# Second attention on 64-row halves: both lanes' scores beside each other, half transposes, three shared pairs of banks

## The chip, the cores and the metric

One Trainium2 chip, all 8 cores. Each core computes two of the 16 sequences and nothing of the others; there is no exchange between cores. The metric is the device time in microseconds of the slowest core, the median of several runs.

## The reference

The input is x of (16, 512, 128). Four layers follow, each with a layer norm ahead of it and a residual behind it:

```
x = x + attn_a(layernorm(x))   # causal, 16 heads of 64, with its own residual, scale 1/8
x = x + ffn(layernorm(x))      # 8 experts of 128x128, two chosen per token, gates normalised
x = x + attn_b(layernorm(x))   # 16 heads of 8, q, k, v and output with biases, scale 8**-0.5,
                               # scores * exp(-alpha*|i-j|) ahead of the softmax, no mask
x = x + ffn(layernorm(x))      # the same experts again
```

The change lies in attn_b. For one sequence it has 16 heads, and for each head scores of 512 x 512 with only 8 features to sum over. Everything is float32; the scores of attn_b are made from a high and a low half of q and k, so that four products (high and low of q with high and low of k) add up to one.

## The kernel before, in words

A core's two sequences are its two lanes, `l` = 0 and 1. Every engine runs the same list of slots (`run`, line 310): lane 1 is `OFFSET` = 4 slots behind lane 0, and a slot does one step of each lane. The order on each engine is written out by hand, and the engines meet only through counted semaphores.

A unit is the scores of one head for one tile of 128 queries against all 512 keys: 64 units a lane in each attention. The heads of attn_b come in four quads of four heads. For a quad, SyncE stacks the features (`stack`, lines 364 to 377): 32 features of the quad (four heads of 8) are copied four times, below each other, into 128 rows, each copy with another pairing of the high and low halves of q and k. Four transfers do it, each of 32 rows from SBUF to SBUF. GpSimd makes one padded copy of the keys for each head of the quad (`pad_keys`, 417 to 429): the stacked keys times a column of `head_rows`, which is zero outside the head's rows. With these zeros one matmul over all 128 rows gives the scores of one head, with all four products in it.

A unit of attn_b then goes this way, one step in each line:
- TensorE: scores, one 128-row matmul of 512 columns into a bank of PSUM (line 1275).
- VectorE: scores times the decay, into SBUF, with the maximum of each row (947).
- GpSimd: maximum less this, in place (447).
- TensorE, three slots later: four transposes of 128 x 128 into a bank (1286).
- ScalarE, one slot later: exponential of the bank into SBUF (616).
- TensorE: for every eight units of a lane, the products of values and probabilities, 32 matmuls into the lane's bank `O` (1250). Every second time the finished quad is copied by ScalarE (604), turned by TensorE (1258) and normalised by VectorE (926 and 929).

On TensorE a lane's step in a slot is: scores of unit n, transposes of unit n - 3, then products or a turned quad where they are due, and then the other lane's step. PSUM has eight banks. Six are three pairs, `duo`, of which lane 0 uses the first and lane 1 the second of each pair (`R[l]`); the other two are `O[0]` and `O[1]`. In attn_b each lane turns through its own three banks: scores in `R[l][2n % 3]`, transposes in `R[l][(2n+1) % 3]`.

The first attention, attn_a, does not work that way. There a step of both lanes is one step (`both_a`): the scores of the two lanes are matmuls of 64 rows, lane 0's on one half of TensorE's rows and lane 1's on the other (1179), and a transpose of 128 x 128 is two of 64 rows (1198), each writing the bank of its half. The three pairs of banks turn for both lanes together.

Of the kernel before, what the change touches and what calls it, by code (L numbers as in the profile page):

```python
# [17 lines left out]
BATCH, SEQ, DIM = 16, 512, 128  # L18
SEQS = BATCH // CORES
P = 128  # L20
# [19 lines left out]
ROW = 32  # L40
# [40 lines left out]
PAD_AT = [11, 13, 15, 17]  # L81
# [25 lines left out]
def hybrid_kernel(nc, x, wq_t, wk_t, wv, wo, bwq_t, bbq, bwk_t, bbk, bwv_t, bbv, bwo_t, bbo, alpha,  # L107
# [5 lines left out]
    with ctx:  # L113
# [22 lines left out]
        head_rows = sb("head_rows", [P, QUAD])  # L136
# [153 lines left out]
        def scores_bank(l, stage, n):  # L290
            at = n + OFFSET * l if stage == A else n
            return R[l][2 * at % len(R[l])]

        def turned_bank(l, m):
            return R[l][(2 * (m + LAG[B]) + 1) % len(R[l])]

        def turned_halves(l, m, blocks):

            at = m + LAG[A] + OFFSET * l
            return duo[(2 * at + 1) % len(duo)][:, :, HALF * l:HALF * l + HALF_P * blocks]  # L300
# [5 lines left out]
        def turned_before(l, at):  # L306

            return min(max(at - OFFSET * l - LAG[A], 0), UNITS)

        def run(head_a, unit_a, tail_a, head_b, unit_b, tail_b, both_a=None):  # L310
# [17 lines left out]
            for t in range(LANE_SLOTS + OFFSET * (SEQS - 1)):  # L328
                at = [t - OFFSET * l for l in LANES]
                if both_a and all(0 <= x < TAIL_A_AT for x in at):  # L330
                    both_a(at)
                else:
                    for l in LANES:
                        slot(l, at[l])

        @block.sync
        def _(sp):
# [26 lines left out]
            def stack(l, g):  # L364

                feats = slice(ROW * g, ROW * g + ROW)
# [26 lines left out]
        def _(pool):  # L393
# [23 lines left out]
            def pad_keys(l, g, hh):  # L417

                if (g, hh) == (0, 0):
                    pool.wait_ge(l_const, 16 * 4)  # L420
                pool.wait_ge(stacked[l][g], REPS * 16)
                head = QUAD * g + hh
                if head >= K_SLOTS:

                    quad, place = (head - K_SLOTS) // QUAD, (head - K_SLOTS) % QUAD
                    pool.wait_ge(sb_done[l], 2 * GROUP * quad + GROUP + 2 * place + 2)
# [982 lines left out]
```

## Time and profile before

| | |
|---|---|
| time, median of 3 runs | 411.73 us (410.74 to 411.91) |
| profiled execution | 409.15 us, span 407.1 us on the slowest core (404.1 to 407.1) |
| TensorE matmul busy | 361.5 us, 89% of the span |
| ScalarE busy | 267.2 us, 66% |
| VectorE busy | 250.8 us, 62% |
| GpSimd busy | 194.3 us, 48% |
| chain that ended last | TensorE 73%, issue 10%, VectorE 8%, ScalarE 5% |
| largest line of the chain | line 1286, the transposes of attn_b, 14%; line 1275, its scores, 8% |

The shares of the span are averages over stages that differ much. Attn_a runs from about 25 to 190 us, the first experts to about 228, the units of attn_b from 242 to 369, and the second experts to the end. In the rows below, PE is TensorE, PEld its loads of weights, DVE VectorE, ACT ScalarE, POOL GpSimd and SP SyncE. A row of a timeline gives the start and the time from the start of the first to the end of the last of the instructions that it joins; matmuls overlap, so that one that takes 0.48 us can be followed by the next after 0.24.

### The profile page before, as it was taken

The page shows a single profiled execution, that of the slowest core. Times are in us where ns is not written, and L with a number is a line of the kernel's source. Part 1 is how long each engine was busy: PE and PEld are TensorE (multiplying, and loading weights), DVE is VectorE, ACT ScalarE, POOL GpSimd, SP SyncE. Part 2 cuts the span into 40 slices and gives each one's busy share as a digit, 9 for nine tenths or more (in the row PEclk, how much of TensorE's full clock was granted, in tenths as well). Part 3 has the DMA queues.
Part 4 walks back from the last instruction along what each step waited for, and adds up shares of the span by engine and source line. Part 5 has one row for each costly group of instructions (what it writes and reads, how often), then busy time and mean ns, then how long its engine had stood idle before and what let it go on. Part 6 is the DMA issues. An engine that isn't in the chain of part 4 may idle for free.

```text
span 407.1 us, 9724 instructions; the slowest of 8 cores (404.1 to 407.1 us)
## 1 busy us (share of the span) xinstructions
PE 361.5 (89%) x3188; PEld 275.0 (68%) x3188; DVE 250.8 (62%) x997; ACT 267.2 (66%) x692; POOL 194.3 (48%) x315
## 2 busy tenths in 40 slices
PE   1497898899889988999999848999999999997996
PEld 1365666666566655657988626877877887875885
DVE  1875755655565555431477868776776786754784
ACT  2258998999999999973048314765675675663364
POOL 2614444444443345431000539998798799560000
PEclk9998999999999999989999997999999999999899
DMA  7610000000000000000000057022000000000001
GB/s 197 192 42 2 2 1 2 2 2 2 1 2 2 3 2 2 0 3 2 0 2 1 2 119 174 20 53 54 0 3 2 2 2 2 1 2 2 1 2 52
DMA packets 10993, 9.72 MB, mean 24 GB/s; under 512 B 2336, under 2 KB 8384, under 8 KB 10944
## 3 DMA queue, kind: packets, MB, share of 16 engines
q1 hardware_dynamic: 9600, 8.25, 8.0%
q10 hardware_dynamic: 1344, 0.85, 0.7%
q8 instruction: 26, 0.43, 0.5%
q14 instruction: 23, 0.19, 0.2%
HBM read 4.38 MB, written 0.52 MB: 12 GB/s over the span
## 4 chain that ended last, share of the span: by engine, by line
PE 73%; issue 10%; DVE 8%; ACT 5%; DMA 2%; POOL 1%; SPq 0%; DVEq 0%; ACTq 0%; POOLq 0%
PE R L1286 14%; PE R L1275 8%; PE O L1250 7%; PE O L1151 7%; PE R L1179 6%; PE R L1198 5%; PE O L1041 5%; PE O L1042 3%; PE O L1043 3%; PE R L1237 3%; DMA tokens<-in 2%; PE R L1041 2%; PE O L1081 2%; ACT units L579 2%; PE R L1043 2%
## 5 line engine op out<-in xcount | busy, mean ns | idle before, releaser
L438 POOL TENSOR_SCALAR units<-units,inverse_sum 128x128 f32<-128x128 f32 (+3 forms) x128 | 66.4, 533 | 99.1 <-DVE inverse_sum L859 98.8
L616 ACT ACTIVATE probs_t<-R 128x512 f32<-128x512 f32 x128 | 75.4, 600 | 52.3 <-PE R L1286 46.7
L947 DVE CUSTOM_DVE_ANT_0 units<-R,decay 128x512 f32<-128x512 f32 x128 | 85.7, 691 | 34.6 <-issue 29.7
L870 DVE CUSTOM_DVE_ANT_0 units<-R,causal 128x128 f32<-128x128 f32 (+3 forms) x128 | 57.9, 485 | 62.7 <-issue 30.1
L447 POOL TENSOR_SCALAR units<-units,max_b 128x512 f32<-128x512 f32 x128 | 87.0, 694 | 16.4 <-DVE max_b L947 16.1
L1286 PE MATMUL R<-ident,units 128*128 128x128 f32 x512 | 77.8, 276 | 1.7 <-DVE max_b L947 1.6
L579 ACT ACTIVATE units<-units,neg_max 128x128 f32<-128x128 f32 (+3 forms) x128 | 72.6, 574 | 5.5 <-DVE neg_max L870 5.4
L1286 PEld LDWEIGHTS R<-ident,units 128*128 128x128 f32 x512 | 63.4, 142 | 12.4 <-issue 4.5
L1275 PE MATMUL R<-k_pad,parts 128*128 128x512 f32 x128 | 62.1, 492 | 4.7 <-POOL k_pad L428 4.6
L566 ACT ACTIVATE probs_t<-R 128x128 f32<-128x128 f32 (+3 forms) x128 | 49.3, 443 | 5.1 <-PE R L1198 4.9
L1179 PE MATMUL R<-k_pad,parts 64*128 64x384 f32 (+3 forms) x384 | 49.0, 349 | 0.6 <-ACT probs_t L566 0.5
L1198 PE MATMUL R<-ident,units 64*128 64x64 f32 x640 | 34.1, 229 | 12.7 <-DVE neg_max L870 10.2
L1198 PEld LDWEIGHTS R<-ident,units 64*128 64x128 f32 x640 | 28.9, 140 | 21.5 <-issue 14.8
L1151 PE MATMUL O<-probs_t,tokens 128*64 128x512 f32 (+3 forms) x256 | 39.4, 451 | 1.6 <-issue 1.6
L1179 PEld LDWEIGHTS R<-k_pad,parts 64*128 64x128 f32 x384 | 31.3, 190 | 11.3 <-issue 7.5
L403 POOL TENSOR_TENSOR rstd<-var_eps,minus_half 128x4 f32<-128x4 f32 x8 | 8.2, 1026 | 63.6 <-DVE var_eps L752 63.6
L1151 PEld LDWEIGHTS O<-probs_t,tokens 128*64 128x64 f32 x256 | 18.1, 140 | 20.8 <-issue 17.0
L1275 PEld LDWEIGHTS R<-k_pad,parts 128*128 128x128 f32 x128 | 24.6, 195 | 11.0 <-issue 10.1
L1250 PE MATMUL O<-probs_t,heads_a 128*32 128x256 f32 x512 | 30.9, 382 | 0.0
L579 ACT ACTIVATION_READ_ACCUMULATOR units<-units,neg_max 128x1 f32 x128 | 26.9, 210 | 0.0
L428 POOL TENSOR_SCALAR k_pad<-parts,head_rows 128x512 fp32r<-128x512 f32 x32 | 22.0, 688 | 6.3 <-DMA parts<-heads_a 6.3
L1250 PEld LDWEIGHTS O<-probs_t,heads_a 128*32 128x32 f32 x512 | 15.0, 110 | 10.9 <-issue 2.7
(141 smaller groups left out, 549.4 us busy)
## 6 DMA issues: line engine op xcount, KB each, us to landing
parts<-heads_a SPq DMA_DIRECT2D x32, 128.0 KB, 2.4
heads_a<-in SPq DMA_DIRECT2D x2, 512.0 KB, 9.4
tokens<-in SPq DMA_DIRECT2D x2, 256.0 KB, 6.3
probs_t<-in ACTq DMA_DIRECT2D x2, 256.0 KB, 5.7
probs_t<-in SPq DMA_DIRECT2D x2, 256.0 KB, 8.7
wo_sb<-in SPq DMA_DIRECT2D x1, 512.0 KB, 12.6
out<-tokens SPq DMA_DIRECT2D x4, 128.0 KB, 1.9
decay<-in SPq DMA_DIRECT2D x1, 448.0 KB, 5.4
```

The source lines that it names most:

```text
L438: nc.gpsimd.tensor_scalar(probs_a[l][:, m % P_SLOTS[A], 0:cols], probs_a[l][:, m % P_SLOTS[A], 0:cols], inverse_sum[l][:, m:m + 1], 1.0, A ...
L447: nc.gpsimd.tensor_scalar(logits_b[l][:, m % P_SLOTS[B], :], logits_b[l][:, m % P_SLOTS[B], :], -1.0, max_b[l][:, m:m + 1], ALU.mult, ALU. ...
L579: nc.scalar.activation(probs_a[l][:, e % P_SLOTS[A], 0:cols], probs_a[l][:, e % P_SLOTS[A], 0:cols], ACT.Exp, scale=-1.0, bias=neg_max[l][ ...
L616: nc.scalar.activation(probs_tb[l][:, t // 2 % PT_SLOTS_B, :, P * (i % 2):P * (i % 2) + P], turned_bank(l, t)[:, :].rearrange("p (j q) -> ...
L870: nc.vector.tensor_tensor_reduce(out=probs_a[l][:, n % P_SLOTS[A], 0:cols], in0=scores_bank(l, A, n)[:, 0:cols], in1=causal[:, SEQ - cols: ...
L947: nc.vector.tensor_tensor_reduce(out=logits_b[l][:, e % P_SLOTS[B], :], in0=scores_bank(l, B, e)[:, :], in1=decay[:, first:first + SEQ], s ...
L1151: mm = nc.tensor.matmul(O[l][DK * hh:DK * hh + DK, P * j:SEQ], v_a[l][:, j, DK * (h % V_HEADS):DK * (h % V_HEADS) + DK], probs_t[l][:, h % ...
L1179: mm = nc.tensor.matmul(scores_bank(l, A, n)[:, 0:cols], q[rows, slot, queries], k[rows, slot, 0:cols], start=(which == 0), stop=(which == 2))
L1198: mm = nc.tensor.transpose(to[:, half, HALF_P * j:HALF_P * j + HALF_P], of[rows, P * j:P * j + P], ident[rows, rows])
L1250: mm = nc.tensor.matmul(O[l][ROW * hh:ROW * hh + ROW, HALF * half:HALF * half + HALF], v_b[l][:, j, QUAD * g + hh:QUAD * g + hh + 2, :].re ...
L1275: nc.tensor.matmul(scores_bank(l, B, n)[:, :], q_stack[l][:, g, P * i:P * i + P], k_pad[l][:, (QUAD * g + hh) % K_SLOTS, :], start=True, s ...
L1286: mm = nc.tensor.transpose(turned_bank(l, m)[:, P * j:P * j + P], logits_b[l][:, m % P_SLOTS[B], P * j:P * j + P], ident[:, :])
```

## The change

Scores of attn_b become matmuls of 64 rows. `stack` lays a quad out in two halves of 64 rows, each with four copies of the 16 features of two heads, in eight transfers of 16 rows instead of four of 32. `pair_rows`, the sum of two columns of `head_rows` that VectorE adds up once during attn_a, keeps the first or the second head of both halves, so that a quad has two padded copies of keys instead of four, each for two heads. Lane 0 and lane 1 are four slots apart, which is two heads, so that their scores always lie in different halves, and `scores_b` issues them next to each other. Transposes are halves of 64 rows, as in attn_a. The three pairs of banks turn for both lanes together, and `O` stays. `both_b` is the step of both lanes: scores of both, transposes of both, then products and turned quads. In ScalarE each exponential waits for the transposes of both lanes. In the tail, the turn of a lane's heads waits for the other lane's last exponential.

```
-PAD_AT = [11, 13, 15, 17]
+PAD_AT = [10, 12]
...
+        def turned_halves(l, stage, m, blocks):
+
+            at = m + LAG[stage] + OFFSET * l
             return duo[(2 * at + 1) % len(duo)][:, :, HALF * l:HALF * l + HALF_P * blocks]
...
-                    sp.wait_ge(k_padded[l], QUAD * (g - 1))
+                    sp.wait_ge(k_padded[l], 2 * (g - 1))
                 k_place = QUADS + g % 2
-                for r in range(REPS):
-                    rows, q_half, k_half = slice(ROW * r, ROW * r + ROW), r // 2, 2 + r % 2
-                    sp.dma_start(parts[l][rows, g:k_place + 1:k_place - g, :].bitcast(f32),
-                                 qk_parts[l][feats, q_half:k_half + 1:k_half - q_half, :]).then_inc(stacked[l][g], 16)
+                for two in range(2):
+                    feats = slice(ROW * g + 2 * HD * two, ROW * g + 2 * HD * two + 2 * HD)
+                    for r in range(REPS):
+                        first, q_half, k_half = HALF_P * two + 2 * HD * r, r // 2, 2 + r % 2
+                        sp.dma_start(parts[l][first:first + 2 * HD, g:k_place + 1:k_place - g, :].bitcast(f32),
+                                     qk_parts[l][feats, q_half:k_half + 1:k_half - q_half, :]).then_inc(stacked[l][g], 16)
...
+            def exponentiate_turned(l, n, other):
+
+                t = n - LAG[B] - 1
                 if 0 <= t < UNITS:
                     i = unit_b(t)[2]
                     act.wait_ge(tb_done[l], t + 1)
+                    if 0 <= other - LAG[B] - 1 < UNITS:
+                        act.wait_ge(tb_done[1 - l], other - LAG[B])
...
+                nc.vector.tensor_tensor(pair_rows[:, :], head_rows[:, 0:2], head_rows[:, 2:4], ALU.add).then_inc(alpha_ready, 1)
...
+            def scores_b(units):
...
+                    turned = [turned_before(x, at - 1, B) for x in LANES]
+                    if turned[0] == 0:
+                        if n >= len(duo):
+                            pe.wait_ge(decayed[l], n - len(duo) + 1)
+                    else:
+                        for x in LANES:
+                            if turned[x] and (len(units) == 1 or x == l):
+                                pe.wait_ge(ptb_ready[x], turned[x])
+                for l, n in units:
+                    g, hh, i = unit_b(n)
+                    rows = slice(HALF_P * (hh // 2), HALF_P * (hh // 2) + HALF_P)
+                    nc.tensor.matmul(scores_bank(l, n)[:, :], q_stack[l][rows, g, P * i:P * i + P], k_pad[l][rows, (2 * g + hh % 2) % K_SLOTS, :],
                                      start=True, stop=True).then_inc(sb_done[l], 1)
+
+            def turn_b(l, n, at, others):
+
+                m = n - LAG[B]
+                pe.wait_ge(shifted[l], m + 1)
+
+                for x in others:
+                    if m == 0 and x != l:
+                        pe.wait_ge(qkb_plain[x], 2)
+                    if scored_before(x, at) > scored_before(x, at - 1):
+                        pe.wait_ge(decayed[x], scored_before(x, at))
+                    elif turned_before(x, at - 2, B):
+                        pe.wait_ge(ptb_ready[x], turned_before(x, at - 2, B))
+                to, of = turned_halves(l, B, m, TILES), logits_b[l][:, m % P_SLOTS[B], :]
+                for j in range(TILES):
+                    for half in range(2):
+                        rows = slice(HALF_P * half, HALF_P * half + HALF_P)
+                        mm = nc.tensor.transpose(to[:, half, HALF_P * j:HALF_P * j + HALF_P], of[rows, P * j:P * j + P], ident[rows, rows])
+                mm.then_inc(tb_done[l], 1)
...
+            def both_b(n):
+                scores_b([(l, n[l]) for l in LANES if n[l] < UNITS])
+                turn_lanes_b(dict(enumerate(n)), n[0])
+                for l in LANES:
+                    rest_b(l, n[l])
+
             def turn_heads_b(l):
 
                 pe.wait_ge(hb_ready[l], QUADS)
+                pe.wait_ge(ptb_ready[1 - l], UNITS)
```

## Rows read from the trace of the kernel before

**Rows 1.** Stretches: length, busy PE, PEld, DVE, ACT, POOL; granted clock, DMA, GB/s.

```profile
120.00:150.00 30.00, 27.38 (x278) 19.28 (x280) 15.47 (x75) 27.57 (x84) 12.43 (x24) 1.00 0.01 2
150.00:180.00 30.00, 27.62 (x290) 18.91 (x288) 15.61 (x79) 28.33 (x87) 13.27 (x26) 0.96 0.01 2
...
246.00:248.00 2.00, 2.00 (x10) 1.82 (x10) 0.78 (x3) 0.60 (x1) 2.00 (x4) 0.50 0.63 144
...
260.00:280.00 20.00, 19.97 (x191) 15.82 (x184) 14.27 (x43) 12.78 (x22) 19.64 (x30) 1.00 0.12 28
```

**Rows 2.** Chain of waits in the second attention: start, us on the chain, what.

```profile
258.88 1.86 PE O L1250 x32
...
281.41 0.44 PE O L1258 x4
...
300.74 0.23 PE R L1275
300.97 0.44 PE R L1286 x4
...
359.50 1.86 PE O L1250 x32
```

**Rows 3.** Timeline of the first attention: start, us, engine, line, operation.

```profile
120.13 0.71 PE L1198 MATMUL R<-ident,units 64*128 64x64 f32 x16 [0.15 <-DVE neg_max L870]
120.77 0.39 PE L1041 MATMUL O<-wv_hi,parts 128*128 128x256 f32 x1
...
123.99 0.96 PE L1179 MATMUL R<-k_pad,parts 64*128 64x512 f32 x6
...
126.57 0.46 PE L1198 MATMUL R<-ident,units 64*128 64x64 f32 x8
```

**Rows 4.** Timeline of the second attention, single steps and their followers.

```profile
242.32 2.33 PE L1275 MATMUL R<-k_pad,parts 128*128 128x512 f32 x4 [4.59 <-POOL k_pad L428]
...
243.10 0.69 DVE L947 CUSTOM_DVE_ANT_0 units<-R,decay 128x512 f32<-128x512 f32 x1 [3.59 <-PE R L1275]
...
251.30 0.69 DVE L947 CUSTOM_DVE_ANT_0 units<-R,decay 128x512 f32<-128x512 f32 x1
251.44 7.40 POOL L447 TENSOR_SCALAR units<-units,max_b 128x512 f32<-128x512 f32 x11
...
251.91 0.08 DVE L947 DVE_READ_ACCUMULATOR2_ANT max_b<- 128x1 f32 x1
...
291.08 0.50 PE L1275 MATMUL R<-k_pad,parts 128*128 128x512 f32 x1
...
291.75 0.69 DVE L947 CUSTOM_DVE_ANT_0 units<-R,decay 128x512 f32<-128x512 f32 x1 [2.03 <-issue]
...
363.48 0.69 DVE L947 CUSTOM_DVE_ANT_0 units<-R,decay 128x512 f32<-128x512 f32 x1 [0.41 <-issue]
...
364.32 0.63 PE L1286 MATMUL R<-ident,units 128*128 128x128 f32 x4 [0.25 <-DVE max_b L947]
...
367.44 1.09 ACT L616 ACTIVATE probs_t<-R 128x512 f32<-128x512 f32 x2
```

**Rows 5.** SyncE's issues, and GpSimd's first pads that wait for them (timeline).

```profile
15.37 1.36 SPq L356 DMA_DIRECT2D be_sb<-in  x4
17.17 0.43 SPq L358 DMA_DIRECT2D bk_sb<-in  x1
...
236.81 0.76 SPq L376 DMA_DIRECT2D parts<-heads_a  x1
239.53 0.59 SPq L376 DMA_DIRECT2D parts<-heads_a  x1
...
241.48 2.03 POOL L428 TENSOR_SCALAR k_pad<-parts,head_rows 128x512 fp32r<-128x512 f32 x3 [6.31 <-DMA parts<-heads_a]
```

**Rows 6.** Groups of instructions: busy us, mean ns, idle time ahead.

```profile
L616 ACT ACTIVATE probs_t<-R 128x512 f32<-128x512 f32 x128 | 75.4, 600 | 52.3 <-PE R L1286 46.7
L566 ACT ACTIVATE probs_t<-R 128x512 f32<-128x512 f32 x32 | 17.7, 616 | 0.0
```

More of the change, by code:

```diff
@@ L304, in scored_before, with turned_before, run @@
             return min(max(at - OFFSET * l, 0), UNITS)
-        def turned_before(l, at):
-            return min(max(at - OFFSET * l - LAG[A], 0), UNITS)
-        def run(head_a, unit_a, tail_a, head_b, unit_b, tail_b, both_a=None):
+        def turned_before(l, at, stage=A):
+            return min(max(at - OFFSET * l - LAG[stage], 0), UNITS)
+        def run(head_a, unit_a, tail_a, head_b, unit_b, tail_b, both_a=None, both_b=None):
             def slot(l, t):
@@ L331, in run @@
                     both_a(at)
+                elif both_b and all(UNITS_B_AT <= x < TAIL_B_AT for x in at):
+                    both_b([x - UNITS_B_AT for x in at])
                 else:
@@ L415, in second_input, with pad_keys @@
                                         ALU.add).then_inc(bo_added[l], 1)
[L417 to L426, printed above, removed]
+            def pad_keys(l, g, which):
+                if (g, which) == (0, 0):
+                    pool.wait_ge(alpha_ready, 2)
+                pool.wait_ge(stacked[l][g], 2 * REPS * 16)
+                pad = 2 * g + which
+                if pad >= K_SLOTS:
+                    pool.wait_ge(sb_done[l], 2 * GROUP * (g - 2) + 2 * GROUP)
                 hold(pool, pool_passed)
-                nc.gpsimd.tensor_scalar(k_pad[l][:, head % K_SLOTS, :], k_stack[l][:, g % 2, :].bitcast(f32), head_rows[:, hh:hh + 1], 1.0,
+                nc.gpsimd.tensor_scalar(k_pad[l][:, pad % K_SLOTS, :], k_stack[l][:, g % 2, :].bitcast(f32), pair_rows[:, which:which + 1], 1.0,
                                         ALU.mult, ALU.mult).then_inc(k_padded[l], 1)
@@ L483, in full_step_b @@
                 step_b(l, n)
[L485 to L487 removed]
+                for which, at in enumerate(PAD_AT):
                     if n >= at and (n - at) % (2 * GROUP) == 0 and (n - at) // (2 * GROUP) + 1 < QUADS:
[L489 removed]
+                        pad_keys(l, (n - at) // (2 * GROUP) + 1, which)
             def tail_b(l, k):
@@ L946, in step_b @@
                     first = P * (TILES - 1 - i)
-                    nc.vector.tensor_tensor_reduce(out=logits_b[l][:, e % P_SLOTS[B], :], in0=scores_bank(l, B, e)[:, :], in1=decay[:, first:first + SEQ],
+                    nc.vector.tensor_tensor_reduce(out=logits_b[l][:, e % P_SLOTS[B], :], in0=scores_bank(l, e)[:, :], in1=decay[:, first:first + SEQ],
                                                    scale=1.0, scalar=-3e38, op0=ALU.mult, op1=ALU.max,
@@ L1178, in scores_a @@
                         q, k = (q_lo if which == 2 else q_hi)[l], (k_lo if which == 1 else k_hi)[l]
-                        mm = nc.tensor.matmul(scores_bank(l, A, n)[:, 0:cols], q[rows, slot, queries], k[rows, slot, 0:cols], start=(which == 0), stop=(which == 2))
+                        mm = nc.tensor.matmul(scores_bank(l, n)[:, 0:cols], q[rows, slot, queries], k[rows, slot, 0:cols], start=(which == 0), stop=(which == 2))
                         if which == 2:
@@ L1277, in step_b, with turn_lanes_b, rest_b @@
+            def turn_lanes_b(n, at):
+                first = True
+                for l in sorted(n):
+                    if 0 <= n[l] - LAG[B] < UNITS:
+                        turn_b(l, n[l], at, LANES if first else [])
+                        first = False
+            def rest_b(l, n):
                 m = n - LAG[B]
                 if 0 <= m < UNITS:
-                    pe.wait_ge(shifted[l], m + 1)
-                    if n - 1 < UNITS:
-                        pe.wait_ge(decayed[l], n)
-                    else:
-                        pe.wait_ge(ptb_ready[l], m - len(R[l]) + 1)
@@ L1285, in step_b @@
-                    for j in range(TILES):
-                        mm = nc.tensor.transpose(turned_bank(l, m)[:, P * j:P * j + P], logits_b[l][:, m % P_SLOTS[B], P * j:P * j + P], ident[:, :])
-                    mm.then_inc(tb_done[l], 1)
                     if m % GROUP == 1 and m > GROUP:
```

70 lines of the change are left out of this document (32 added, 38 removed).

## Prediction

> **What bounds the kernel now.** I read the busy time by stretch first [rows 1]. In the first attention (120 to 150 us) ScalarE is busy 27.6 of 30 us and TensorE 27.4. In the second attention (260 to 280 us) TensorE is busy all of the 20 us at full clock, VectorE 14.3, GpSimd 19.6, ScalarE 12.8. The chain of waits over that stretch [rows 2] then shows that TensorE bounds it: pieces of 0.23 us (scores) and 0.44 us (four transposes) follow each other with nothing between, broken only by 1.86 us of products and now and then 0.44 us for the turned quad. A slot (one unit of each lane) is 2 x 0.67 = 1.35 us of TensorE. From the products at 258.88 to those at 359.50, the first and the last of 14 within the units, 13 intervals of four slots take 100.62 us, 7.74 us each. This is the stretch that the change can shorten; its beginning and its drain are worked out apart.
>
> **TensorE's own work, part by part.** What 64-row work costs is seen in the first attention, which uses both forms already [rows 3]. Six matmuls 64x512 take 0.96 us from the first start to the last end; one after the other at the 0.23 us of [rows 2] they would take over 1.5, so the two lanes run beside each other. Sixteen half transposes take 0.71 us and eight 0.46, so one more costs 0.031 us, and sixteen hold the queue for 0.50. A slot falls to 0.23 + 0.50 = 0.73 us. Were TensorE still the bound, four slots with one set of products would take 4 x 0.73 + 1.86 + 0.22 (the turned quad, 0.44 in every second interval) = 5.0 us.
>
> **But the banks make a new loop.** With three pairs of banks, the transposes of slot t go to the pair that held the scores of slot t-1, so they wait until VectorE has read those scores for both lanes; the scores of slot t go where the transposes of slot t-2 were, and wait for both of ScalarE's exponentials. In the old rotation each lane had its own three banks, and while one lane waited TensorE worked for the other. I price the new loop with single rows [rows 4]:
> - scores to the first decay: a matmul that waited takes 0.50 us, and VectorE starts 0.17 later (291.08 to 291.75): 0.67. One that follows transposes without a gap has some 0.40 (six in 0.96, three pairs 0.24 apart, leave some 0.4 for the last, [rows 3]), so 0.57.
> - one decay to the next: 0.61 (251.30 to 251.91, where the accumulator's read of 0.08 begins).
> - start of the second lane's decay to the transposes that wait for it: 0.84 (363.48 to 364.32).
> - start of the transposes to the next scores: 0.50; with products between them 0.64 (120.13 to 120.77, sixteen halves and the change to full rows, [rows 3]) + 1.86 = 2.50.
>
> A lap over two slots without products is 0.50 + 0.57 + 0.61 + 0.84 = 2.52. A lap with them is 2.50 + 0.67 + 0.61 + 0.84 = 4.62. Products come every fourth slot, so four slots cost 4.62 + 2.52 = 7.14, and with 0.22 for the turned quad 7.36 us, against 7.74. VectorE stands still behind the products, because they stand ahead of the next scores in TensorE's queue and only one slot of scores is in hand. Other chains are shorter: VectorE alone 4 x 1.22, GpSimd 4 x 2 x 0.67 (eleven shifts in 7.40, [rows 4]) + 0.7 for a pad = 6.1, ScalarE's path (0.71 + 0.04 to the exponential, two of them 1.09, 0.15 back to TensorE: 1.99, then 2.02 through VectorE to the transposes after next) 4.01 over three slots, or 1.34 a slot where no products come. Gain: 13 x 0.38 = **4.9 us**. Nothing in the trace shows this lap itself. Its lower bound is the slowest engine (6.1, gain 21 us), its upper bound each lap 0.2 us longer, as four waits whose release to TensorE is read at 0.15 [rows 3] could each add 0.05 (7.76, no gain). I take the sum of the rows.
>
> **The start.** The first scores wait for SyncE [rows 5]. The first stacking transfer is issued at 236.81, four take until 239.53, some 0.64 each after the first; the pads start at 241.48, which is 2.59 after the fourth one's issue, and scores 0.84 later. After the change each quad has eight transfers of half the rows. Each costs its issue: 0.60 for the old ones, 0.43 for a load of 64 KB in 128 rows, 0.34 for one of 8 rows. The old ones are the nearest row, with the same source, target and queue, so I take 0.60 (bounds 0.34 and 0.64). Lane 0's quad is there at 236.97 + 7 x 0.60 + 2.59 = 243.8 instead of 241.5, lane 1's after 15 more at 248.6. The pad of lane 1 stands in GpSimd's queue ahead of lane 0's shifts and the first common slot needs it: scores of slot 4 at 248.6 + 0.84 = 249.4. The clock is at its lower level then, 1.2 GHz (0.50 at 246 to 248, [rows 1]), the lap is longer (transposes 1.0, scores to decay 0.78 as at 242.32 to 243.10), 1.5 us a slot: slot 8 at 255.4. Four slots at 1.35 bring slot 12 at 260.8, and with its wait and transposes (0.8 + 0.64) the products start at 262.25, against 258.88 before: **+3.4 us**. With an issue of 0.34 the bound is the lane's own first four slots and it is +0.1; with 0.64 it is +3.9. SyncE's later quads (eight issues, 5 us) are needed ten slots or more after they can start, and stay hidden behind those slots; if that cover went, a late quad would cost up to 2.5 us.
>
> **The other edits.** The pads halve from 32 to 16 of some 0.68 us (three in 2.03, [rows 5]); they leave GpSimd, which does not bound, so nothing. The sum of two mask columns on VectorE lies in the first attention, where VectorE is busy 15.5 of 30 us [rows 1]: nothing, 0.2 us without that cover. The exponential reads two half banks; ScalarE's copies of that form in the first attention take 0.62 where the plain exponential takes 0.60 [rows 6]; off the path. The wait of the turned heads for the other lane's last exponential: the last products of lane 1, next in TensorE's queue, need it anyway, so +0.6 at most, one exponential [rows 6]. Followed with the same rows, the drain from the products at 359.50 to the last ones takes 10.1 us against 10.3, as lane 0's exponential, last products and turned quad follow each other in either order: **-0.2**, between -1 and +1.
>
> Sum: -4.9 + 3.4 - 0.2 = -1.7 us. The profiled execution took 409.15 us (407.1 span and 2.05 around it), so 407.4; the median of the runs is 2.58 above it, so **410.0 us**.
>
> **The rivals.**
> 1. The lap is hidden and the slowest engine bounds the stage: 6.1 instead of 7.36 us per four slots, 13 x 1.64 = 21 us, 3.4 back at the start: 394. For it: GpSimd at 19.6 of 20 us. Against it: the order written out in the code lets no second slot of scores pass the products. The Trainium skill, "TensorEngine Tiling (Array Packing)", section PSUM Bottleneck, says the same of its own accord: tiling speeds the array and not the reading of PSUM, which may become the bound; by that rule alone the time would be this one.
> 2. The lap is longer, the slower side: waits on two lanes at once make each lap 0.2 us longer than its rows. Four slots are 7.76, the gain is gone and the start's 3.4 stays: 411.73 + 3.4 + 0.3 - 0.2 = 415.2. It decides from 0.07 us a lap, where the total is zero. For it: no row shows this loop. Against it: each edge is a row with its wait in it.
> 3. The clock falls. TensorE is then 70% busy instead of 100%, in bursts. One 30 us stretch of the first attention shows 1.00 throughout, one 0.96 [rows 1], that is 8% of it at the lower level, 1.2 instead of 2.4 GHz. At it four slots cost 2.5 + 0.5 + 0.2 more, 3.2 us; at 8% of 13 intervals 3.3 us, total 413.3; over the whole stage 41 us. The Trainium skill, "TensorE: Matmul & The Clock Gate", section on psum-queue depth-cycling, tells of a kernel whose clock went up and down for just such short pauses between banks; [rows 1] shows it in small.
> 4. The new transfers are cheap (0.34): 411.73 - 4.9 + 0.1 - 0.2 = 406.7. For it: half the rows. Against: the 64 KB load at 0.43.
> 5. The lanes do not run side by side: transposes 1.0 and no gain in a lap, 8.1 us: +8 us, 420. Against: [rows 3].
>
> **How the numbers follow.** Chances: the forecast with its lap and start 0.42; rival 1 0.10; rival 2 0.20; rival 3 0.08; rival 4 0.17; rival 5 0.03. The forecast's own range is 407.5 to 412.5 (lap +-0.07, issue 0.5 to 0.64). The whole range 404.5 to 415.2 leaves out rival 1, rival 5 and a fallen clock. A measurement tells 0.3%, 1.2 us, from no change: faster takes rival 1, rival 4 and half of the forecast, 0.50; the same takes a quarter of it and parts of rival 2, 0.25; slower the rest, 0.25.
>
> **What would show it.** Right: products every 7.3 to 7.4 us per four slots; VectorE idle some 1.5 us behind them; the transposes' wait ended by VectorE's decay; TensorE some 70% busy there; SyncE issuing sixteen transfers until about 246 and lane 1's pad at 248 to 249. Wrong: products every 6 us with GpSimd unbroken (1); over 7.7 us (2); a granted clock below 0.95 from 260 to 350 us (3); pads at 242 (4).

## The result, and the profile after

The changed kernel takes 414.35 us (median of 11 runs, 411.77 to 415.06) against 411.98 us of the kernel before beside it: a ratio of 1.0055, 95% interval 1.0035 to 1.0075, or 1.4 to 3.1 us slower. 410.0 us and "faster" were forecast. The profiled execution takes 414.8 us, with a span of 413.0 us on core 5 (407.5 to 413.0).

By stage, from the first starts of the stacking transfers, the scores, the products and the last products in both traces, in us (where one number stands, all cores agree to 0.1; the 13 intervals lie between the first and the last of the 14 products within the units):

| stretch | before | after | difference | forecast |
|---|---|---|---|---|
| first stacking issue to first scores | 5.5 | 7.9 to 8.0 | +2.4 | +2.3 |
| first scores to first products | 16.5 to 16.7 | 18.6 to 19.0 | +2.3 | +1.1 |
| 13 intervals of four slots | 100.65 | 98.27 (two cores 99.6) | -2.4 | -4.9 |
| those products to the last ones | 10.29 | 9.88 | -0.4 | -0.2 |
| last products to the end (the tail) | 37.4 to 37.6 | 37.3 to 41.1 | see below | 0 |

The first four rows add up to +1.9 us instead of -1.7. The stretches of the changed kernel, as in [rows 1] (columns: busy TensorE, its loads, VectorE, ScalarE, GpSimd; granted clock, DMA share, GB/s), core 5:

```profile
256.00:258.00 2.00, 2.00 (x30) 1.83 (x27) 1.28 (x5) 1.09 (x2) 1.56 (x3) 0.50 0.61 104
258.00:260.00 2.00, 1.99 (x20) 1.31 (x20) 1.72 (x5) 1.21 (x3) 1.66 (x3) 0.54 0.60 106
260.00:280.00 20.00, 16.69 (x294) 11.05 (x292) 14.26 (x46) 12.92 (x24) 18.53 (x28) 1.00 0.56 95
380.00:382.00 2.00, 2.00 (x11) 1.94 (x10) 1.81 (x8) 0.15 (x1) 0.00 (x0) 0.50 0.00 0
```

TensorE, which was never idle from 260 to 280 us, is now idle for 3.3 of those 20 us, and no other engine is full. Two more things stand there: the clock is still at 1.2 GHz at 258 us, where it had been up since 250 in the kernel before, and it is down once more in the tail. The chain of waits over one interval of four slots, as in [rows 2]:

```profile
316.64 1.86 PE O L1261 x32
318.51 0.43 PE R L1299 x2
318.93 0.49 PE R L1318 x16
319.42 0.30 PE R L1299
...
319.80 0.22 DVE units L958
320.02 0.31 issue
320.33 0.08 DVE max_b L958
320.42 0.60 DVE units L958
321.02 0.01 DVE max_b L958
321.03 0.55 DVE units L958
...
323.17 0.72 PE R L1318 x16
323.88 1.86 PE O L1261 x32
```

Scores, decay and transposes take turns on the chain, and products stand between them: the loop through the banks, not one engine. Its edges can be read in the timelines of TensorE and VectorE, as in [rows 4]:

```profile
318.44 0.50 PE L1299 MATMUL R<-k_pad,parts 64*128 64x512 f32 x2
320.56 0.71 PE L1318 MATMUL R<-ident,units 64*128 64x64 f32 x16 [0.85 <-DVE max_b L958]
321.06 0.51 PE L1299 MATMUL R<-k_pad,parts 64*128 64x512 f32 x2
...
323.17 0.72 PE L1318 MATMUL R<-ident,units 64*128 64x64 f32 x16
323.81 1.93 PE L1261 MATMUL O<-probs_t,heads_a 128*32 128x256 f32 x32
325.68 0.66 PE L1269 MATMUL O<-ident,probs_t 128*128 128x128 f32 x4
326.26 0.51 PE L1299 MATMUL R<-k_pad,parts 64*128 64x512 f32 x2
```

```profile
319.11 0.69 DVE L958 CUSTOM_DVE_ANT_0 units<-R,decay 128x512 f32<-128x512 f32 x1 [1.04 <-issue]
319.72 0.69 DVE L958 CUSTOM_DVE_ANT_0 units<-R,decay 128x512 f32<-128x512 f32 x1
...
321.71 0.69 DVE L958 CUSTOM_DVE_ANT_0 units<-R,decay 128x512 f32<-128x512 f32 x1
322.32 0.69 DVE L958 CUSTOM_DVE_ANT_0 units<-R,decay 128x512 f32<-128x512 f32 x1
...
326.37 0.26 DVE L937 RECIPROCAL inverse_b<-O 128x16 f32<-128x16 f32 x1 [1.82 <-PE O L1269]
326.66 0.48 DVE L940 TENSOR_TENSOR tokens<-O,inverse_b 128x32 f32<-128x32 f32 x4
327.06 0.68 DVE L958 CUSTOM_DVE_ANT_0 units<-R,decay 128x512 f32<-128x512 f32 x1
```

Edge by edge: scores to decay 0.67 behind products (318.44 to 319.11; forecast 0.67); decay to decay 0.61 (0.61); second decay to transposes 0.84 (319.72 to 320.56; 0.84); transposes to scores 0.50 (0.50); scores to decay without products 0.65 (321.06 to 321.71; forecast 0.57). Four slots take 7.24 to 7.27 us without a turned quad and 7.86 to 7.98 with one. VectorE's 1.04 us of idle time behind the products, and 1.82 where a quad is turned, are the forecast starvation. The turned quad holds TensorE for 0.58 (325.68 to 326.26). Its normalisation (326.37 to 327.06) stands ahead of the decay in VectorE's queue, so that scores to decay is now 0.80, some 0.15 more.

SyncE's issues and GpSimd's first pads, as in [rows 5]:

```profile
237.22 20.85 SPq L375 DMA_DIRECT2D parts<-heads_a  x33
...
244.27 1.36 POOL L426 TENSOR_SCALAR k_pad<-parts,pair_rows 128x512 fp32r<-128x512 f32 x2 [8.70 <-DMA parts<-heads_a]
```

33 issues in 20.85 us are 0.63 each: an issue costs as much for half the rows as it did before (some 0.64 in the prediction's rows).

### The profile page after: what moved, and what is told of

Read it like the earlier page. It is cut to its first block, busy times and chain, and to the rows that moved or that the text cites. A ratio compares the mean times of both kernels' runs of the same rounds, so it can differ in the third digit from the quotient of the medians.

```text
span 413.0 us, 10745 instructions; the slowest of 8 cores (407.5 to 413.0 us)
## 1 busy us (share of the span) xinstructions
PE 345.0 (84%) x3700; PEld 250.3 (61%) x3700; DVE 247.9 (60%) x998; ACT 262.4 (64%) x692; POOL 183.7 (44%) x299
## 4 chain that ended last, share of the span: by engine, by line
PE 61%; DVE 14%; issue 12%; ACT 5%; DMA 3%; SPq 2%; POOL 1%; DVEq 0%; ACTq 0%; POOLq 0%
PE R L1318 7%; PE O L1162 7%; PE R L1190 6%; PE O L1261 6%; DVE units L958 6%; PE R L1209 5%; PE O L1052 5%; PE R L1299 4%; PE O L1053 3%; PE O L1054 3%; PE R L1248 3%; PE R L1052 2%; DMA tokens<-in 2%; SPq L375 2%; PE O L1092 2%
## 5 line engine op out<-in xcount | busy, mean ns | idle before, releaser
L613 ACT ACTIVATE probs_t<-R 128x512 f32<-128x512 f32 x128 | 69.8, 595 | 59.1 <-PE R L1318 56.8
L958 DVE CUSTOM_DVE_ANT_0 units<-R,decay 128x512 f32<-128x512 f32 x128 | 82.4, 687 | 32.9 <-issue 20.2
L1318 PE MATMUL R<-ident,units 64*128 64x64 f32 x1024 | 48.0, 233 | 18.5 <-DVE max_b L958 16.1
L1318 PEld LDWEIGHTS R<-ident,units 64*128 64x128 f32 x1024 | 42.0, 144 | 35.0 <-issue 29.0
L1209 PE MATMUL R<-ident,units 64*128 64x64 f32 x640 | 34.3, 229 | 12.8 <-DVE neg_max L881 10.0
L1299 PE MATMUL R<-k_pad,parts 64*128 64x512 f32 x128 | 36.1, 519 | 9.3 <-POOL k_pad L426 7.8
L1209 PEld LDWEIGHTS R<-ident,units 64*128 64x128 f32 x640 | 29.0, 141 | 21.7 <-issue 14.9
L1190 PEld LDWEIGHTS R<-k_pad,parts 64*128 64x128 f32 x384 | 31.2, 189 | 11.3 <-issue 7.5
L1162 PEld LDWEIGHTS O<-probs_t,tokens 128*64 128x64 f32 x256 | 18.1, 140 | 20.7 <-issue 16.5
L1299 PEld LDWEIGHTS R<-k_pad,parts 64*128 64x128 f32 x128 | 15.2, 206 | 17.2 <-issue 15.3
L644 ACT ACTIVATE heads_a<-R 128x512 f32<-128x512 f32 x16 | 9.6, 601 | 19.7 <-PE R L1054 19.1
L870 DVE RECIPROCAL inverse_sum<-row_sum 128x1 f32<-128x1 f32 x128 | 16.0, 154 | 9.7 <-ACT units L575 9.5
```

What stands on the lines that cost most here:

```text
L613: nc.scalar.activation(probs_tb[l][:, t // 2 % PT_SLOTS_B, :, P * (i % 2):P * (i % 2) + P].rearrange("p j (a c) -> p a j c", a=2), turned_ ...
L958: nc.vector.tensor_tensor_reduce(out=logits_b[l][:, e % P_SLOTS[B], :], in0=scores_bank(l, e)[:, :], in1=decay[:, first:first + SEQ], scal ...
L1162: mm = nc.tensor.matmul(O[l][DK * hh:DK * hh + DK, P * j:SEQ], v_a[l][:, j, DK * (h % V_HEADS):DK * (h % V_HEADS) + DK], probs_t[l][:, h % ...
L1190: mm = nc.tensor.matmul(scores_bank(l, n)[:, 0:cols], q[rows, slot, queries], k[rows, slot, 0:cols], start=(which == 0), stop=(which == 2))
L1209: mm = nc.tensor.transpose(to[:, half, HALF_P * j:HALF_P * j + HALF_P], of[rows, P * j:P * j + P], ident[rows, rows])
L1299: nc.tensor.matmul(scores_bank(l, n)[:, :], q_stack[l][rows, g, P * i:P * i + P], k_pad[l][rows, (2 * g + hh % 2) % K_SLOTS, :], start=Tru ...
```

## The experiments

Each time is followed by its ratio to runs of the kernel before on the same chip (medians 411.65 to 412.11 us), with a 95% interval. A "fall" is a stretch in which the granted clock goes down to 1.2 GHz.

**Is the tail part of it?** In the changed kernel's profile four cores take 41.0 us from the last products to the end and one 39.6, at a clock of 1.2 GHz for up to 10.2 us; the kernel before takes 37.4 to 37.6 on all, with a fall of 3.4 us. First the kernel before once more.

> The kernel before, unchanged, once more, to see how its cores' spans and granted clocks spread over executions. In the changed kernel's profile four cores run the stretch from the last products to the end in 41.0 us, against 37.4 on every core of the kernel before, because the granted clock is at its lower level there for 10.2 us instead of 3.4. Theory: that fall belongs to the changed kernel; then the clocks of the kernel before stay at 0.978 to 0.987 on every core of every execution and its spans within about 3 us of each other. Rival: any execution of either kernel has it now and then, and the one profile of before, at 409.15 us, happened to be without it; then some cores of the kernel before show 0.96 and spans 3 to 4 us above the others, in the executions at 412 us, and the fall explains nothing of the difference. Time either way 411.5 to 412.5 us.

411.87 us (1.0003, 0.9978 to 1.0028). Its profile shows 37.2 to 37.6 us in the tail on all cores, so it settles nothing by itself. In another execution of it three cores are at 409.5 to 410.2 us with a mean clock of 0.971, beside three at 404.6 to 406.4 with 0.986 or 0.987, which points to the rival; but some 4 us of spread stand ahead of the stage too (first stacking issue at 233.5 to 237.7 us). The kernel `b_eight_issues` below, which has the old units, shows the long fall on two cores (10.2 us, with tails of 40.7 and 40.8). Its cores 5 and 0 (granted clock third from the right):

```profile
381.00:383.00 2.00, 2.00 (x11) 2.00 (x11) 1.69 (x11) 0.00 (x0) 0.00 (x0) 0.50 0.00 0
```

```profile
381.00:383.00 2.00, 2.00 (x14) 1.82 (x14) 1.62 (x11) 0.20 (x1) 0.28 (x1) 1.00 0.01 4
```

Then the pause ahead of it was filled, in both kernels:

```
                 if k == 4:
+                    if l == 1:
+                        keep_busy(14)      # transposes of ident into a bank nobody reads
                     turn_heads_b(l)
```

> The changed kernel with 14 idle transposes added on TensorE in the pause of 2.13 us ahead of lane 1's turned heads, where the granted clock then falls in the profile of the changed kernel on four cores for 10 us. Theory (the fall in the tail, up to 3.65 us on a core, comes with that pause and lies in the median, since one core of eight nearly always has it): last products to end 37.4 us on all cores and time 411.5 to 413 us. Rival (it has another cause, or the time is set without it): cores with 39 us or more remain and time 414 to 415 us.

> The kernel before with the same 14 idle transposes in the same pause. Theory (the kernel before has the same fall in most executions, and its profile at 409.15 us lacked it by chance): time 409 to 410.5 us, and the difference to the changed kernel with them stays at 2 to 3 us. Rival (the fall belongs to the changed kernel alone): 411.5 to 412.5 us as without them.

412.42 us (ratio 1.0018, 0.9999 to 1.0037) and 409.66 us (0.9949, 0.9937 to 0.9961). Both lose about 2 us, and the tail is 37.2 to 38.6 us on every core of both profiles. So a typical execution of either kernel must have the long fall on its slowest core, and the difference between them is 2.8 us without it: the tail explains nothing of the result. (Of the 0.9 us beyond the sum of the stages, falls of 3.4 us remain in both profiles: each costs a core some 1.3 us, in the intervals of two cores of the changed kernel and in the tail of five, against one core of the kernel before.) That it comes with the pause is shown; why a core has it in one execution and not in the next is not.

**The start: issues.** In the kernel before, each transfer of 32 rows was split in two of 16:

> The kernel before, but each stacking transfer of 32 rows is split in two of 16 rows, so that a quad takes eight issues of SyncE as in the changed kernel; scores, banks, transposes and slots are the kernel before's. Theory (the issues alone make the start late): first scores 7.9 us behind the first stacking issue instead of 5.5, and the first products at least 2.5 us later, 4 to 5 us if the granted clock also stays at its lower level longer, as it does in the changed kernel (17 us from the start of the stage instead of 7); time 414.5 to 416.5 us. Rival (the start is late because of the scores on 64 rows and the new banks): first scores under 6.5 us behind the first issue, time 411.5 to 413 us.

413.87 us (1.0041, 1.0015 to 1.0066), 0.6 us short of the theory's range. First scores 7.9 us behind the first issue, as in the changed kernel; first scores to first products 16.5 to 17.05, the 13 intervals 100.6 as before. The issues alone are the +2.4, and of the other +2.3 at most 0.5. In the other direction:

```
-                for two in range(2):
+                for two in range(1 if g == 0 else 2):     # the rest of quad 0 is issued by ScalarE
```

> The changed kernel, but the second four stacking transfers of each lane's first quad are issued by ScalarE's queue beside SyncE's first four, instead of behind them. Theory (the eight issues of 0.6 us in a row open the stage late, and the late second lane keeps the granted clock at 1.2 GHz): first scores 1.8 us earlier after the first stacking issue, lane 1's scores some 3.7 us earlier, and the first products 3 to 5 us earlier; time 409 to 411.5 us. Rival (the transfers themselves, not their issues, set the start, or the clock rises no sooner): first scores within 0.5 us of the changed kernel's 7.9 us behind the first issue; time 413.5 to 415 us.

410.5 us (0.9983, 0.9957 to 1.0009). First scores 6.1 to 6.4 us behind the first issue, first scores to first products 17.9 to 19.0: 1.7 us earlier and then some 0.4 more, short of the 3 to 5 us that the theory wanted. The time fell by 3.0 us by the two ratios; the 0.9 us beyond these stages were not taken apart. The Trainium skill, "Perfetto Trace Analysis", section DMA Optimizations, says that balancing transfers over the engines that can issue them may help where making their descriptors, and not moving the data, is the limit; the 1.7 us agree with that.

**The start: the clock.** Read in stretches of 1 us, the clock of the changed kernel is at its lower level for 17.1 us (one core 20.5) from the pause ahead of the first scores on, that of the kernel before for 6.8 on all cores (10.2 on one core of `b_tail_busy`, which has the same start). Idle transposes in the pauses:

> The changed kernel with idle transposes of the identity added on TensorE (into a bank that nothing reads): 52 in the pause ahead of the first scores and 22 in lane 0's four slots alone. Theory (of the 18.8 us from the first scores to the first products, 2.3 more than before, most is the granted clock, at 1.2 GHz for 17 us from the stage's start): the clock is at 2.4 GHz when the common slots begin, first scores to first products 16 to 17 us, time 411.5 to 413 us. Rival (the first slots are longer by themselves, through the banks and the second lane's late quad): 18.5 us or more from scores to products with the clock up, time 414 us or more.

414.61 us (1.0108, 1.0056 to 1.016): missed as a time, but its cores split. On core 7 the clock never fell, and first scores to first products took 16.96 us; on cores 2, 3, 4 and 6 it fell a little later, lane 0's 22 idle transposes then ran at 1.2 GHz in front of its work, and the stretch took 21.1 to 21.7. The other cores lie between (17.7 on two, 20.4 on one). Core 7 and core 2:

```profile
248.00:250.00 2.00, 1.12 (x12) 0.52 (x12) 2.00 (x7) 0.79 (x2) 2.00 (x4) 1.00 0.46 83
```

```profile
248.00:250.00 2.00, 2.00 (x17) 1.67 (x17) 0.38 (x2) 0.00 (x0) 1.14 (x2) 0.50 0.65 107
```

With the clock up all the time the stretch is thus 1.8 us shorter, on one core. `best_of_all` below agrees: its five cores whose clock never fell take 17.35 us, against 18.8 to 18.9 in `late_scalar_tail` where the clock is low for 17.1 us. But the kernel before has 6.8 us at the lower level in its own 16.5. For the 10.3 us more I estimate 1.3 of the 2.3 us, from the cores of `late_scalar_tail`: 18.35, 18.8 and 19.2 us with 13.6, 17.1 and 20.5 us of low clock, some 0.42 for each 3.4. The other 1 us was not taken apart.

What keeps the clock down? Parts of the change were undone one by one: scores on 128 rows (`a_full_rows`, with the old stacking and pads), transposes of 128 rows (`a_full_transposes`), both (`a_full_both`, which keeps the common step and the three pairs of banks).

```
-                    rows = slice(HALF_P * (hh // 2), HALF_P * (hh // 2) + HALF_P)
-                    nc.tensor.matmul(scores_bank(l, n)[:, :], q_stack[l][rows, ...], k_pad[l][rows, ...],
+                    nc.tensor.matmul(scores_bank(l, n)[:, :], q_stack[l][:, ...], k_pad[l][:, ...],
```
```
                 for j in range(TILES):
-                    for half in range(2):
-                        ...
+                    mm = nc.tensor.transpose(to[:, P * j:P * j + P], of[:, P * j:P * j + P], ident[:, :])
```

> The changed kernel with one part of the change undone: the scores are again on all 128 rows, one lane behind the other (stacking of four transfers a quad, four pads a quad, as in the kernel before); the three pairs of banks, the half transposes of both lanes and the slots stay. Theory (the lap is VectorE's and the banks', not TensorE's: the second lane's scores come 0.23 us later, behind the first lane's decay of 0.61 us): four slots stay at 7.2 to 7.4 us, 14 products over 98 to 100 us; the first scores come 5.5 us behind the first stacking issue instead of 7.9, and part of the 2.3 us between first scores and first products returns, as TensorE has more rows at work: time 409.5 to 412 us. Rival (the scores side by side are what shortens the lap): two laps of four slots 0.23 to 0.46 us longer each, 14 products over 104 to 110 us, time 417 us or more. Second rival (GpSimd's 16 more pads of 0.68 us make it the bound): four slots 7.5 us or more with GpSimd busy nine tenths.

> The changed kernel with another part undone: each unit is turned by four transposes of 128 rows into one bank, one lane behind the other, instead of eight of 64 rows; scores, stacking and the order of the slots stay. Theory (a lap of the banks holds the transposes of both lanes, 0.50 us side by side and 0.88 us in a row): four slots with two laps 0.76 us longer, 7.25 to 8.0 and 7.87 to 8.6, 14 products over 107 to 109 us instead of 98.3; and if it is the work on half the rows that keeps the granted clock at its lower level after the stage's start (TensorE is 9 tenths busy there and the clock stays at 0.50), the clock is up earlier than 17 us into the stage and first scores to first products fall from 18.8 us towards 17. Time 420 to 424 us. Rival (other waits hide the transposes): 13 intervals under 100 us and time 412 to 415 us; and the clock rises no earlier if it is the pauses that hold it down.

> Scores on all 128 rows and transposes of 128 rows, but in the changed kernel's order: one step for both lanes, three pairs of banks that turn for both. So far the granted clock stayed at 0.50 for 6.8 us from the stage's start in the kernel before, 17.1 in the changed kernel, 13.6 with full-row scores alone undone and 17.1 with full transposes alone undone. Theory (work on half the rows keeps it there, and either kind is enough): 6.8 to 7 us at the lower level as in the kernel before. Rival (the common step with its waits keeps it there): 13 us or more, with full rows everywhere. The lap with full rows is the longest of all by either: four slots 8.1 us and more, 14 products over 108 to 112 us, time 421 to 428 us.

| | time | ratio | four slots (without / with a turned quad) | 13 intervals | first scores to products | clock low at the start |
|---|---|---|---|---|---|---|
| changed kernel | 414.35 | 1.0055 | 7.25 / 7.86 to 7.98 | 98.3 | 18.6 to 19.0 | 17.1 to 20.5 |
| a_full_rows | 414.48 | 1.0080 | 7.41 / 8.00 to 8.12 | 100.5 | 19.1 to 20.5 | 13.6 to 17.1 |
| a_full_transposes | 426.94 | 1.0373 | 8.12 / 8.54 to 8.81 | 108.9 | 20.7 to 21.4 | 17.1 |
| a_full_both | 419.09 | 1.0188 | 7.93 / 8.36 to 8.63 | 106.7 | 18.2 to 18.4 | 6.8 |

The clock first. Only with full rows everywhere is it low for 6.8 us as before, in the changed order; either kind of half-row work is enough to keep it low for 13.6 us and more. Pauses of TensorE alone don't explain it. The changed kernel has some, of 0.4 to 1.1 us, until 4.4 us before its clock rises (core 5). But in `a_full_rows` and `a_full_transposes` TensorE works without a pause for the last 7.5 to 11.2 us before its clock rises, and is at 1.2 GHz all that time, while core 0 of `a_full_both` is up 3.3 us behind its last pause of 1.1. Core 0 of `a_full_transposes` (first) and of `a_full_both` (second) both have work at all times here:

```profile
252.00:254.00 2.00, 2.00 (x9) 1.23 (x8) 1.54 (x5) 0.60 (x1) 1.58 (x3) 0.50 0.61 100
```

```profile
252.00:254.00 2.00, 2.00 (x16) 1.56 (x15) 1.75 (x5) 1.75 (x4) 2.00 (x4) 1.00 0.73 162
```

The theory that either kind is enough held, and the rival (the common step) fell. In `a_full_transposes` I had expected the clock up earlier, with the half transposes gone, and it was not. That run also waits 8 us from the first issue to the scores, `a_full_both` 5.5; the same wait with full rows gave 10.2 us of low clock (`b_eight_issues`), not 17.1.

Then the lap. Beside full-row scores the half transposes are worth 106.7 - 100.5 = 6.2 us over 13 intervals, beside half-row scores 108.9 - 98.3 = 10.6. Beside half transposes the scores side by side are worth 100.5 - 98.3 = 2.2 us, and 0.3 in the drain; their stacking costs 2.4 at the start, so that `a_full_rows`, which also loses 0.4 to 1.7 us from first scores to first products, takes about the same time as the changed kernel. My theory there, that they are worth nothing in the lap, missed by 0.16 us per four slots, and its 409.5 to 412 us with it. The times of the other two missed as well: `a_full_transposes` is 3 us over its forecast, as its start grew longer instead of shorter, and `a_full_both`, forecast with the longest lap of all, has a shorter one than `a_full_transposes`. A reason stands in the timelines; `a_full_transposes` has half-row scores behind full-row transposes, `a_full_both` full rows in both:

```profile
319.56 1.06 PE L1316 MATMUL R<-ident,units 128*128 128x128 f32 x8
320.55 0.50 PE L1299 MATMUL R<-k_pad,parts 64*128 64x512 f32 x2
```

```profile
319.87 1.03 PE L1317 MATMUL R<-ident,units 128*128 128x128 f32 x8
320.66 0.71 PE L1300 MATMUL R<-k_pad,parts 128*128 128x512 f32 x2
```

Eight transposes hold the queue for 0.79 us ahead of work of the same form and 0.99 ahead of the other; sixteen halves for 0.50 and, ahead of the full rows of `a_full_rows`, 0.64. So a change of form costs 0.15 to 0.2 us in these rows; `a_full_transposes` changes form twice in every slot, `a_full_both` never between scores and transposes.

**The products' place in the queue.** One edit in the changed kernel (and the normalisation one slot later):

```
                 scores_b([(l, n[l]) for l in LANES if n[l] < UNITS])
-                turn_lanes_b(dict(enumerate(n)), n[0])
                 for l in LANES:
-                    rest_b(l, n[l])
+                    rest_b(l, n[l] - 1)
+                turn_lanes_b(dict(enumerate(n)), n[0])
```

> The changed kernel, but in a slot of both lanes the products (and the turned quad) stand one slot later in TensorE's queue: behind the next slot's scores and ahead of its half transposes, in the stretch in which VectorE multiplies by the decay. The quads' normalisation is one slot later, too. Theory (the products, 1.86 us of TensorE ahead of the next scores, starve VectorE once every four slots, and that caps the gain of the steady stretch at 2.4 us over 13 intervals): two decays of 0.61 us run beside the products, so an interval of four slots falls from 7.25 to 6.8 to 7.0, and from 7.9 to 7.4 with a turned quad; over 13 intervals 4 to 6 us, time 408.5 to 410.5 us. Rival (TensorE's own work fills the lap, wherever the products stand): 14 products over 97.5 to 99 us as now, time 413.5 to 415 us. Second rival (the half transposes then wait for the products, and every lap with products is as long as before, or longer): up to 416 us.

409.74 us (0.9939, 0.9914 to 0.9964): faster than the kernel before. Four slots take 6.95 and 7.54 us, 13 intervals 94.15, the drain 9.58. TensorE and VectorE of its core 0:

```profile
322.72 0.49 PE L1299 MATMUL R<-k_pad,parts 64*128 64x512 f32 x2
323.14 1.93 PE L1261 MATMUL O<-probs_t,heads_a 128*32 128x256 f32 x32
325.01 0.66 PE L1269 MATMUL O<-ident,probs_t 128*128 128x128 f32 x4
```

```profile
323.43 0.69 DVE L958 CUSTOM_DVE_ANT_0 units<-R,decay 128x512 f32<-128x512 f32 x1
324.04 0.69 DVE L958 CUSTOM_DVE_ANT_0 units<-R,decay 128x512 f32<-128x512 f32 x1
```

Two decays run beside the products. That products ahead of scores starve VectorE, and that this caps the gain, is shown. What TensorE waits for next are ScalarE's exponentials:

```profile
327.63 0.50 PE L1299 MATMUL R<-k_pad,parts 64*128 64x512 f32 x2 [0.54 <-ACT probs_t L613]
```

With full-row scores:

> Scores on all 128 rows again (four transfers and four pads a quad), pairs of banks and half transposes of the changed kernel, and the products behind the next scores. Theory (the 64-row halves of the quads give the steady stretch nothing and cost the start 2.5 us and more): first scores 5.5 us behind the first issue, four slots 6.95 to 7.2 us without a turned quad, 13 intervals 94 to 96 us, time 405 to 408 us. Rival (with 8 shifts and 2 pads in four slots GpSimd has 6.7 us of its own work and becomes the bound, as the shifts wait behind pads): 13 intervals 98 us or more, time 409 us or more.

410.96 us (0.9989, 0.9964 to 1.0015): four slots 7.31, 13 intervals 98.1. The numbers are the rival's, but its reason is not: GpSimd is busy 18.8 of 20 us at most. TensorE is full again. It is busy 19.8 of 20 us from 295 to 315, and on its chain scores, transposes and products follow each other (core 0):

```profile
307.20 1.86 PE O L1263 x32
309.07 0.64 PE R L1319 x16
309.71 0.66 PE R L1300 x2
310.37 0.65 PE R L1319 x16
```

Four times 0.64 and 0.66, and 1.86 of products, are 7.1 of the 7.31 us. So once the products have moved, TensorE's own work bounds the stage with full rows and no longer with half rows: the half-row scores are worth 4 us here, more than their stacking costs.

**Together.**

> The two edits that each shortened the changed kernel, together: the first quads' second four transfers issued by ScalarE, and the products behind the next scores. The one shortened the start by 2.2 us, the other 14 products from 98.27 to 94.15 us and the drain from 9.88 to 9.58. Theory (the two lie in different stretches and add): first scores 6.2 us behind the first issue, 13 intervals 94.2 us, time 407 to 408.5 us. Rival (an earlier start is given back later): 409 us or more.

> Four edits of the changed kernel together: the first quads' second four transfers issued by ScalarE, the products behind the next scores, idle transposes in the pause ahead of the first scores (46) and in lane 0's slots alone (22), and 14 in the tail's pause. Theory: 405.4 us as with the first two, less 1.5 to 2 us where the clock stays up at the start, less 1 to 2 us in the tail: 401.5 to 404 us. Rival (the idle transposes hold TensorE's queue where the clock falls all the same, as on five cores of the run with 52 of them, whose common slots began 2.5 us later): 405 to 408 us.

> The changed kernel with the products behind the next scores, ScalarE issuing the second four transfers of the first quads, and the 14 idle transposes in the tail's pause; none at the start. Theory (405.4 us without them had some cores of 41 us in the tail; the transposes took 1.9 to 2.2 us off the median of the changed kernel and of the kernel before): 403 to 404.5 us. Rival (the earlier edits already took the tail's fall away from the slowest core): 405 to 405.7 us.

405.44 us (0.9871, 0.9838 to 0.9905), 405.52 (0.9851, 0.9830 to 0.9872) and 404.91 (0.9841, 0.9810 to 0.9873): by their intervals 4 to 8 us faster than the kernel before, some 8 to 9 faster than the changed kernel, and not to be told from each other. The first came out better than expected, the other two did not gain what the clock promised. In `late_scalar_tail` the four cores whose clock rose soonest (after 13.6 us) lose it again when the units run out, and their drain takes 10.9 to 11.1 us instead of 9.6; in `best_of_all` three cores keep a fall of 3.4 to 6.8 us at the start, and the slowest core is one of them. Core 6 and core 7 of `late_scalar_tail`:

```profile
354.00:356.00 2.00, 2.00 (x24) 0.98 (x20) 0.09 (x2) 0.03 (x1) 0.69 (x1) 0.50 0.04 8
```

```profile
354.00:356.00 2.00, 1.50 (x30) 0.97 (x28) 1.50 (x6) 1.25 (x3) 1.86 (x4) 1.00 0.00 0
```

## Why the prediction was wrong

- **What bounds the stage: right.** The loop through the banks is the bound, all its edges but one came out as read from single rows, and VectorE starves behind the products; moving these (`a_products_late`) shows it. TensorE's busy share was forecast at some 70% and is 83% from 260 to 280 us, as rows overlap and the sum counted only how long each holds the queue.
- **The size of the gain: wrong, -4.9 forecast and -2.4 measured.** The edge of scores to decay for a matmul "that follows transposes without a gap", 0.57, is 0.65; with small change on the rest, four slots take 7.25 instead of 7.14. The term "0.22 for the turned quad" is 0.31 an interval: 0.44 was its own matmuls' time, but it holds the queue for 0.58, and where its normalisation stands ahead of a decay it delays that by 0.15, so that each of the six intervals with a quad is 0.67 longer. Together 7.56 instead of 7.36, 13 times. This miss of 2.5 us alone turns the forecast -1.7 into +0.8.
- **The start: wrong, +3.4 forecast and +4.7 measured.** The issues were right (0.63 each, first scores +2.4). The step that failed is "slot 8 at 255.4. Four slots at 1.35 bring slot 12 at 260.8": slot 8 came nearly there, at 256.3 on a core whose first issue was 0.4 later, but the clock stayed at 1.2 GHz until 259.9, and the four slots took 6.0 us instead of 5.4. I had taken the 6.8 us of low clock of the kernel before for a property of the stage; they belonged to its full-row work. The rest of the miss, slot 8 being 0.5 late among it, was not taken apart.
- **The drain** was -0.4 instead of -0.2.
- **The sum.** -4.9 + 3.4 - 0.2 = -1.7 became -2.4 + 4.7 - 0.4 = +1.9. The result is inside the range, near rival 2's 415.2 us, but by half its mechanism only: a lap is 0.1 us longer, not 0.2, and the start makes up the rest. That the time lies in the range is thus luck; its direction was missed. Rival 1 (an engine bounds) fell: no engine is full in the lap, and those that read PSUM are not either (VectorE 14.3 and ScalarE 12.9 of 20 us); rival 4 fell by the issues. Rival 5 fell: lanes do run side by side, 0.50 for sixteen halves.
- **Rival 3, the clock, was looked for in the wrong place.** From 260 to 350 us it is at 1.00 on six cores and low for 3.4 us on two, which costs these 1.3 us. The Trainium skill, "TensorE: Matmul & The Clock Gate", section on psum-queue depth-cycling, tells of a kernel whose clock went up and down for short pauses between groups of matmuls; in the steady stretch, with TensorE idle for 3.3 of 20 us in such pauses, the trace bears that out on two cores at most. Nor do [rows 1] show it: the fall behind their 0.96 (177.6 to 181.0 us) came while TensorE was busy, with no pause over 0.24 us in the 3 us ahead of it. And at the start the clock stayed low through 7.5 us and more without a pause (`a_full_rows`, `a_full_transposes`).

## What to carry to other kernels

When a change makes an engine's work cheaper, draw the loop that is left and ask what stands in front of it in each queue: here moving the products behind the next scores gave 4.1 us more in the stretch in which the whole change had gained 2.4. Count the issues of a reshaped transfer, not its bytes, and read the clock at the stage's start as something the new form of work must earn again. When spans of one program spread by several us over its cores, compare the kernels stage by stage before any of the tail is put down to the change.

## What the runs showed of the hardware

- TensorE busy without a pause can stay at 1.2 GHz: for 7.5 to 11.2 us in `a_full_rows` and `a_full_transposes`. In all, the clock was low at the stage's start for 13.6 to 20.5 us with half-row scores or half-row transposes (23.9 on one core of `a_tail_busy`), and for 6.8 with full rows in the same order. What it is in half-row work that does this stays open.
- In one execution cores that run the same program differ by a fall of the clock of 3.4 to 10.2 us, worth up to 3.7 us; 14 idle transposes in the pause of 2.13 us ahead of lane 1's turned heads removed the long one and about 2 us of the median, in both kernels.
- Idle transposes are no free cover: where the clock falls in spite of them, they run at 1.2 GHz ahead of the work (21.1 to 21.7 us instead of 18.8 on four cores of `a_kept_busy`).
